# Two products through the output weights instead of a sum in front of them

**Profiler page.** One profiled execution on the slowest core, in us unless ns is written; L12 is line 12 of the kernel. 1 busy time (PEld: TensorE's weight loads), 2 busy tenths in 40 slices (PEclk: granted clock), 3 DMA queues, 4 the chain that ended last, 5 costly groups with the idle time before them and its releaser, 6 DMA issues.

```text
span 182.7 us, 2357 instructions
## 1 busy us (share of the span) xinstructions
PE 131.6 (72%) x657; PEld 95.4 (52%) x657; DVE 159.0 (87%) x342; ACT 109.4 (60%) x211; POOL 124.3 (68%) x166
## 2 busy tenths in 40 slices
PE   0395868888987899999700076757985698889764
PEld 0383435665756788968500032534462466666654
DVE  1999999999998968899989879989969979989952
ACT  3256686355357799788899981444355344554531
POOL 1695878766788897787960698697436757564660
PEclk9999999999999999999965555555799789999999
DMA  5900000000000000000000000000000001001111
GB/s 152 284 12 0 2 0 0 4 2 2 0 0 4 0 0 2 0 4 0 0 0 2 0 0 0 0 0 2 2 4 0 0 0 29 29 29 30 30 29 57
DMA packets 6236, 3.24 MB, mean 18 GB/s; under 512 B 528, under 2 KB 6224, under 8 KB 6224
## 3 DMA queue, kind: packets, MB, share of 16 engines
q1 hardware_dynamic: 5696, 2.85, 5.6%
q10 hardware_dynamic: 528, 0.25, 0.5%
HBM read 2.05 MB, written 1.05 MB: 17 GB/s over the span
## 4 chain that ended last, share of the span: by engine, by line
DVE 35%; PE 24%; ACT 16%; POOL 12%; issue 10%; DMA 2%; POOLq 0%; DVEq 0%; ACTq 0%
PE psum L388 6%; PE psum L377 6%; DVE q_amax L1113 5%; DVE q_round L1116 5%; PE psum L368 4%; DVE q_in L1161 4%; DVE q_round L1119 4%; ACT xh_T L620 4%; PE psum L352 3%; DVE stats L1107 2%; POOL q_fp L905 2%; DMA x_tok<-in_L_attn_x_dram 2%; POOL a_sq L993 2%; DVE denom L1246 2%; POOL denom L1000 2%
## 5 line engine op out<-in xcount | busy, mean ns | idle before, releaser
L897 POOL TENSOR_TENSOR q_val<-q_in,q_inv 128x960 f32<-128x960 f32 (+3 forms) x20 | 29.4, 1472 | 17.4 <-DVE q_inv L1134 17.4
L905 POOL TENSOR_TENSOR q_fp<-q_round,q_nscale 128x960 f32<-128x960 f32 (+3 forms) x20 | 29.0, 1449 | 10.8 <-DVE q_round L1119 10.7
L626 ACT ACTIVATE silu<-psum 128x352 f32<-128x352 f32 x32 | 14.9, 465 | 25.0 <-PE psum L368 24.8
L388 PE MATMUL psum<-down_T,xh_T 128*128 128x128 f32 x180 | 23.9, 282 | 6.1 <-ACT xh_T L620 5.9
L388 PEld LDWEIGHTS psum<-down_T,xh_T 128*128 128x128 f32 x180 | 21.4, 191 | 12.8 <-ACT xh_T L620 12.7
L620 ACT COPY xh_T<-psum 128x1024 f32<-128x1024 f32 (+1 forms) x15 | 13.7, 916 | 16.2 <-PE psum L352 16.2
L409 PE MATMUL psum<-a_T,proj_w 128*128 128x256 f32 x96 | 22.2, 380 | 0.0
L1113 DVE TENSOR_REDUCE q_amax<-q_in 128x60 f32<-128x960 f32 (+3 forms) x21 | 19.1, 908 | 1.3 <-ACT q_in L590 0.7
L1119 DVE SCALAR_TENSOR_TENSOR q_round<-psum,q_round 128x960 f32<-128x960 int32 (+4 forms) x22 | 19.5, 885 | 0.8
L1116 DVE SCALAR_TENSOR_TENSOR q_round<-psum,q_val 128x960 f32<-128x960 int32 (+4 forms) x22 | 19.1, 866 | 1.2 <-ACT psum L608 1.0
L590 ACT ACTIVATE q_in<-x_tok,norm_shift,norm_scale 128x128 f32<-128x128 f32 x32 | 13.5, 482 | 9.8 <-POOL norm_shift L891 9.8
(11 more groups left out here) (119 smaller groups left out, 305.8 us busy)
## 6 DMA issues: line engine op xcount, KB each, us to landing
x_tok<-in_L_attn_x_dram SPq DMA_DIRECT2D x4, 256.0 KB, 4.5
out_dram<-x_tok SPq DMA_DIRECT2D x7, 128.0 KB, 1.8
w_raw<-in_L_ffn_w_down_dram SPq DMA_DIRECT2D x1, 176.0 KB, 4.6
w_raw<-in_L_ffn_w_gate_dram ACTq DMA_DIRECT2D x1, 128.0 KB, 3.6
w_raw<-in_L_ffn_w_up_dram SPq DMA_DIRECT2D x1, 128.0 KB, 3.6
proj_raw<-in_L_attn_wa_dram SPq DMA_DIRECT2D x1, 128.0 KB, 2.9
proj_raw<-in_L_attn_wq_dram SPq DMA_DIRECT2D x1, 64.0 KB, 3.7
proj_raw<-in_L_attn_wk_dram SPq DMA_DIRECT2D x1, 64.0 KB, 3.6
```

The costliest lines, as they stand in the source:

```text
L388: mm = nc.tensor.matmul(psum[:, DN, t * D:(t + 1) * D], xh_T[0:n, s % 2, t, c, :], down_T[0:n, c, :], start=(c == 0), stop=(c == NCH - 1))
L897: nc.gpsimd.tensor_tensor(blocks(q_val[:, slot, lo:hi]), blocks(q_in[:, slot, lo:hi]), spread(q_inv[:, slot, lo // BLOCK:hi // BLOCK], n), ...
L905: nc.gpsimd.tensor_tensor(blocks(q_fp4[:, slot, lo:hi]), blocks(q_round[:, slot, lo:hi]), spread(q_nscale[:, q % 3, lo // BLOCK:hi // BLOC ...
```

**Starting point.**

- time, median of 2 runs: 184.99 us (184.93 to 185.05)
- the profiled execution's own time: 184.53 us
- its span in the trace: 182.7 us
- VectorE busy: 159.0 us (87%)
- TensorE matmul busy: 131.6 us (72%)
- GpSimd busy: 124.3 us (68%)
- ScalarE busy: 109.4 us (60%)

**Task.**

```python
a_complex = jax.lax.complex(magnitude * jnp.cos(phase), magnitude * jnp.sin(phase))
_, y = jax.lax.associative_scan(binary_operator, (a_complex, kv_), axis=1)
y = q * jnp.real(y)          # real(y) = cos * scan(cos * kv) + sin * scan(sin * kv)
y = y * jax.nn.silu(g)
return y @ wo                # and x = x + this
```

**Patch.** VectorE no longer adds the two halves. It multiplies the cosine half by the gated query as soon as that half is there. GpSimd multiplies the sine by the gated query, in place, ahead of turning the sine half back, so that this half is gated too. TensorE sends both halves through the output weights, four products each, into the same bank. In GpSimd's program `sine_kv(3)` moves behind the layer norm's scale of the first chunk, and the new multiplies are put in.

```diff
@@ project_out, TensorE
                 pe.wait_ge(y_ready, c + 1)
                 for t in range(CHUNK_TILES):
                     at = c * CHUNK + t * P
-                    mm = nc.tensor.matmul(psum[:, OUT[c], t * D:(t + 1) * D], y_out[:, at:at + P], wo_sb[:, :],
+                    nc.tensor.matmul(psum[:, OUT[c], t * D:(t + 1) * D], y_out[:, at:at + P], wo_sb[:, :],
+                                     start=False, stop=False, skip_group_check=True)
+
+                pe.wait_ge(sin_back, c + 1)
+                for t in range(CHUNK_TILES):
+                    at = c * CHUNK + t * P
+                    mm = nc.tensor.matmul(psum[:, OUT[c], t * D:(t + 1) * D], y_half[:, at:at + P], wo_sb[:, :],
                                           start=False, stop=True, skip_group_check=True)
                 mm.then_inc(attn_out, 1)
@@ GpSimd
             def sine_back(c):
                 at = slice(c * CHUNK, (c + 1) * CHUNK)
                 pool.wait_ge(scanned, 2 * c + 1)
+                pool.wait_ge(sine_gated, c + 1)
                 nc.gpsimd.tensor_tensor(y_half[:, at], sine[:, at], tangent[:, at], ALU.mult).then_inc(sin_back, 1)
+
+            def sine_gate(c):
+                at = slice(c * CHUNK, (c + 1) * CHUNK)
+                pool.wait_ge(kv_sined, c + 1)
+                pool.wait_ge(q_gate_ready, c + 1)
+                nc.gpsimd.tensor_tensor(sine[:, at], sine[:, at], q_gate[:, at], ALU.mult).then_inc(sine_gated, 1)
 
             sine_kv(0)
             sine_kv(1)
             gated(0)
+            sine_gate(0)
             sine_back(0)
             sine_kv(2)
-            sine_kv(3)
             gated(1)
+            sine_gate(1)
             sine_back(1)
             layer_norm_scale(1, 0)
+            sine_kv(3)
             gated(2)
+            sine_gate(2)
             sine_back(2)
             value_batch(1, 0)
             layer_norm_scale(1, 1)
             gated(3)
             fp4_batch(1, 0)
+            sine_gate(3)
             value_batch(1, 1)
             layer_norm_scale(1, 2)
             sine_back(3)
@@ recombine, VectorE
                 nc.vector.tensor_tensor(low, low, recip[:, at], ALU.mult).then_inc(cos_back, 1)
                 dve.wait_ge(cos_back, c + 1)
-                dve.wait_ge(sin_back, c + 1)
                 dve.wait_ge(q_gate_ready, c + 1)
-                nc.vector.tensor_tensor(low, low, y_half[:, at], ALU.add).then_inc(y_sum, 1)
-                dve.wait_ge(y_sum, c + 1)
                 nc.vector.tensor_tensor(y_out[:, at], low, q_gate[:, at], ALU.mult).then_inc(y_ready, 1)
```

More of the change, by code:

```diff
@@ L244, in macaron @@
         cos_back = sem("cos_back")
-        y_sum = sem("y_sum")
+        sine_gated = sem("sine_gated")
         y_ready = sem("y_ready")
```

**Predicted.** The prediction took GpSimd as the tighter engine, its queue setting the second FFN's start. Later turn +1.15, last chunk's products +0.9 and TensorE's higher clock -1.5 made about +0.6 us: 185.6 us, range 183.4 to 188.0 us, 8 times in 10.

**After the run.** Slower: a run takes 1.7% more time than it did.

| | before | after |
|---|---|---|
| median | 184.85 us (183.06 to 185.93, 10 runs) | 187.88 us (186.66 to 189.91, 11 runs) |
| ratio | | 1.0168, 95% interval 1.0123 to 1.0213 |
| the profiled execution's own time, its span | 184.53 us, 182.7 us | 186.66 us, 184.9 us |

The kernel became slower by 3.0 us in the medians; the interval lies clear of 1 and reaches a little past 2%. The profiled execution of after is the fastest of its 11 runs, so its profile holds 2.1 us of that. All ratios in this document are taken from the faster runs alone, those within 1.5% of the fastest of the same kernel, while the medians are of all runs.

What follows compares the result with a forecast made beforehand.

Steps and rivals of the forecast that it cites:

- GpSimd delays the start of the FFN by 1.15 us: Second FFN's first batch: sine multiplies overrun GpSimd's idle time, FP4 multiply near 124.0 us, TensorE's turn about +1.15 us.
- the three multiplies ahead of it: GpSimd before the second FFN's first batch: three sine multiplies, 3.7 us, overrun about 2.3 us of idle time.
- The last chunk's second products are on the chain, +0.9 us: Last chunk on TensorE: four more products through the output weights lie on the chain and add about +0.9 us.
- A higher clock of TensorE in the gate and up products gives back 1.5 us of at most 2.0: Second FFN's start: fewer gaps let gate and up products run largely at 2.4 GHz, about -1.5 us.
- the rise of the kernel before: TensorE's clock before the change: said to rise only near 128 us, after some 4 us of nearly unbroken work.
- The saved additions give nothing more, since the FFN's start hangs on GpSimd: Chunk loop, 105 to 124 us: removing VectorE's 0.70 us addition per chunk brings no further gain.
- The rival of the forecast, TensorE as the loop's limit near 188 us: Chunk loop: clock stays 1.2 GHz, TensorE limits at 6.2 us a chunk, turn about +1.9 us; no separate chance given.

**Why the forecast had the direction and the engine but a fifth of the size.**

The main cause of the slowdown: GpSimd's four new multiplies make its in-order queue the chain that starts the second FFN. With the products kept and the multiplies left out the kernel took 183.97 us, 0.8% faster than before; with the multiplies kept and the second products left out it took 187.06 us, 1.3% slower. The multiplies cost 2.0 to 2.5% (3.7 to 4.7 us) by the times and 2.9 to 3.1 us at the last output in the traces; the four additions taken from VectorE, with nothing put in their place, give back 0.7% (1.3 us) by the times and 1.7 us in the traces. The second products cost about 1 us in the traces (0.95 and 1.15 us at the last output), and nothing that the times resolve.

The forecast was 185.6 us, +0.6 us, from +1.15 - 1.5 + 0.9; measured were 187.88 us, +3.0 us. The time lies inside the range given (183.4 to 188.0 us) by 0.12 us only, thanks to the width of the range and not to the sum: the change was forecast too small by 2.4 us, and two of the three terms missed, both to the same side. Step by step, in the profiled executions (the turn is TensorE's turning of the first FP4 numbers, with which the second FFN starts; the FP4 multiply is GpSimd's instruction that it waits for):

- GpSimd delays the start of the FFN by 1.15 us. Right engine, right place, size off. The FP4 multiply moved from 122.87 to 124.94 us, +2.07 us, and +2.36 us counted from the first scan. I had priced the three multiplies ahead of it at 3.7 us, against 2.3 us of idle time. That alone makes 1.4 us; the 1.15 us in the sum was smaller without a reason given. And the price was too low: from the start of the first multiply of query and gate to the next multiply that depends on nothing just ahead, GpSimd took 4.09 us (104.11 to 108.20 us) with the new multiply between, and 2.46 us before (104.40 to 106.86 us): 1.63 us for each. Each of two starts that wait for the result just ahead of them came about 0.19 us later than it would without. Three times 1.63 less 2.3 is 2.6 us, near the 2.36 us measured. With one of the three multiplies left out, the third chunk's, the FP4 multiply came 1.06 us earlier (one run); it would have been more, but GpSimd then waited 0.50 us for VectorE.
- The last chunk's second products are on the chain, +0.9 us. Right. They run from 136.17 to 137.06 us, 0.89 us, and the chain of work that ended last in the kernel after (start, us, what) goes through them:

```profile
134.15 0.86 PE psum L368 x2
135.00 0.44 PE psum L332 x4
135.44 0.89 PE psum L449 x8
136.34 0.91 PE psum L455 x8
137.24 0.02 issue
137.26 0.59 ACT x_tok L838
```

  Left out and put in, they cost 0.95 and 1.15 us at the last output. (Behind its first piece the profile's chain goes back through VectorE's product that ended at 134.10 us; in the program that gate product waits for ScalarE's silu, which ended at 134.09 us.)

- A higher clock of TensorE in the gate and up products gives back 1.5 us of at most 2.0. This was mis-sized. From the first gate product's start to the third's end it took 4.33 us after (127.39 to 131.72 us) and 4.84 us before (125.78 to 130.62 us): 0.51 us. The up products ran at 1.2 GHz in both kernels, in the first row that before and in the second that after:

```profile
127.11 2.55 PE L377 MATMUL psum<-up_T,pre_T 128*128 128x352 f32 x4
```

```profile
128.52 2.55 PE L377 MATMUL psum<-up_T,pre_T 128*128 128x352 f32 x4
```

  After, the granted clock was 1.00 from 125 to 127 us, where TensorE waited and then did the turn, and 0.50 again from 128 to 131 us. The turn gave another 0.45 us (from its start to the first gate product 1.34 us instead of 1.79 us). Over the whole stretch, from the turn to the fourth gate product, it took 8.10 us after (126.05 to 134.15 us) and 9.07 us before (123.99 to 133.06 us): 0.97 us. Much more wasn't to be had: in three kernels (the products alone, the third chunk's sine multiply left out, GpSimd's first-batch steps moved up) TensorE waited 0.48 to 0.81 us inside the stretch for VectorE's scan of the fourth chunk, and in the kernel after that scan ended only 0.08 us before TensorE needed it. From the scan's end to the fourth gate product those three took 2.32 to 2.33 us, the kernel after 2.68 us, so at most about 0.4 us more was in reach there (an estimate from these rows). And the gain can't be counted on: with only the last sine multiply moved behind other work of GpSimd, the same turn started at the same distance, the stretch took 9.29 us and gave nothing back. In the five kernels with the second products it took 7.15 to 9.29 us, in the three without 8.87 to 9.26 us. I had also read the rise of the kernel before too early, near 128 us: its granted clock was 0.50 in each microsecond up to 130 us, 0.86 in the next and 1.00 in the one behind.
- The terms as measured, +2.07 + 0.89 - 0.97 = +1.99 us, meet the move of the second hidden product (VectorE's multiply behind the second pair's gate and up products) from 137.18 to 139.11 us, +1.93 us.
- The saved additions give nothing more, since the FFN's start hangs on GpSimd. Right for the kernel as changed, by the trace: VectorE's first gated half started 1.9 us sooner after the first scan, and it then waited 1.96, 1.63 and 1.62 us for others. No run puts the additions back beside the multiplies. Not right as a statement on the kernel before: without the additions, and without anything in their place, it was 0.7% faster, and 1.18 us of what went was the first addition's wait for GpSimd. With the multiplies present that gain is gone.
- The rival of the forecast, TensorE as the loop's limit near 188 us, has the measured time and not its reason: with the doubled products alone the kernel was faster than before, and in the kernel after TensorE waited 2.17 and 2.76 us in front of the second and third chunk's products. The trip did get longer there (the FP4 multiply at 20.13 us from the first scan, against 18.42 us with neither part), but with the multiplies present GpSimd is later still, and the longer trip hides behind it: 22.48 us with the products, 22.46 us without.

GpSimd's queue leads into the FFN on two ways: through the FP4 multiply to TensorE's turn, and through the second batch's layer norm scale to VectorE's work on that batch and its scans of the fourth chunk, which TensorE waits for later. In the kernel after both come to the same point within 0.08 us, so a gain on one of them alone counts for little: with two of GpSimd's steps moved up in its order, the FP4 multiply came 1.42 us earlier and the second hidden product only 0.36 us (the profiled execution; its ten runs fall in two groups, so the time doesn't settle it).

What stays open is 0.9 us: the medians differ by 3.0 us and the profiled executions by 2.1 us. That the clock at the start of the FFN can differ where the programs are still the same (8.10 and 9.29 us for the stretch in the kernel after and in the one with its last multiply moved) is of the right size, but no run ties it to the median.

**What to carry to other kernels.**

Before moving a piece of work from a busy engine to one with more idle time, see whether that idle time lies ahead of the engine's next urgent work. Add up what stands in that engine's queue between its last real wait and the instruction others wait for; here 4.9 us of new work went into 2.3 us of idle time. Price an instruction by the distance of starts, with the dependence it will have, and not by its duration. And leave two parts out in turn and both together before believing where the cost is: the part that looked costly here, twice the matmuls, was the cheaper one, about 1 us against 3 us at the last output.

**What the runs showed of the hardware.**

- A dependence inside one queue has a price on GpSimd: 1.41 to 1.43 us from start to start if the second multiply reads what the first wrote and waits for it, 1.22 to 1.24 us if not (both 128x512, duration 1.26 to 1.28 us). The multiply that turns the third chunk's sine half back started 1.41 us after its forerunner in the kernel after, and 1.22 us with the gating multiply ahead of it left out.
- GpSimd is the dearer place for such a multiply: 1.27 us against 0.69 us on VectorE (which reads one of its inputs from PSUM) for 128x512 32-bit numbers, a ratio of 1.8. The Trainium skill, GPSIMD Engine Reference, section "Performance versus the Vector engine", has 1.96 for an addition of 2048 elements; the trace agrees in kind.
- Between 100 and 140 us a small instruction of VectorE (128x32, TENSOR_SCALAR from SBUF to SBUF) took 0.92 to 1.26 us instead of 0.18 us seven times, in six of the eight kernels, and each time it ended within 0.05 us of a GpSimd multiply that had started before it. In the kernel after it is 126.20 us plus 1.06 us, 127.26 us, beside the sine multiply's 125.96 us plus 1.27 us, 127.23 us; with the third chunk's sine multiply left out, 117.85 plus 1.26 us, 119.11 us, beside 117.81 plus 1.26 us, 119.07 us. With the multiply moved away it was 0.18 us. The Trainium skill, SBUF — State Buffer, section "SBUF: two separate sides", states that VectorE, in a two-port mode or with two inputs in SBUF, and GpSimd share a pair of ports as an exclusive lock held for a whole instruction; these rows agree. Such a wait shows in the trace as duration, not as idle time.
- TensorE's granted clock was 0.50 (1.2 GHz) before, in every stretch from 105 to 130 us. After, it rose behind 105 to 110 us, in which the engine was busy without a gap. Busy time by stage, first of the kernel before, then of the kernel after (stretch, its length, us busy of PE, PEld, DVE, ACT and POOL with the instructions, the granted clock, DMA):

```profile
105.00:110.00 5.00, 3.58 (x9) 2.04 (x10) 3.75 (x6) 4.09 (x8) 5.00 (x5) 0.50 0.00 0
110.00:115.00 5.00, 3.17 (x7) 1.30 (x7) 4.93 (x15) 1.21 (x3) 4.16 (x7) 0.50 0.00 0
```

```profile
105.00:110.00 5.00, 5.00 (x18) 3.92 (x19) 4.05 (x5) 3.81 (x7) 4.71 (x5) 0.50 0.00 0
110.00:115.00 5.00, 2.83 (x12) 1.96 (x12) 3.92 (x12) 0.58 (x1) 4.55 (x6) 0.84 0.00 0
```

  The rise came where TensorE mostly waits for others (2.83 us busy of 5). In the run with the last multiply moved the clock was 1.00 and 0.98 from 110 to 120 us, the products ended sooner, TensorE then sat idle for 3.78 us, and from 120 to 130 us, where the FFN starts, it had 0.50. That the idle time made the clock fall is how I read it; no run isolates it, and one speaks for caution: with the third chunk's sine multiply left out, TensorE sat idle for 5.36 us, had 0.51 from 120 to 125 us, and 1.00 from 125 to 130 us.
